# The order of the last routes in a fused attention and expert kernel: batch five's route ahead of the last residual, the list of tiles ahead of batch seven's route

### Which function is being tuned?

```python
x = x + xattn(layernorm(x), ctx, Wq, bq, Wk, bk, Wv, bv, Wo, bo)   # x: 8 x 256 x 256, ctx: 8 x 77 x 192, 16 heads
xt = layernorm(x).reshape(b * s, h)                                # 2048 tokens
logits = xt @ router_w + router_b                                  # 8 experts
probs = softmax(logits); gate = max(probs); idx = argmax(probs)
out_all = einsum('th,ehd->ted', xt, expert_w) + expert_b
y = gate * out_all[token, idx[token]]                              # one expert per token
x = x + y
```

### What was edited?

The logits of batch five (`E - 1`) move ahead of the last output product (`wo` of `L`), where two `warm` matmuls stood. Its `rank` moves ahead of batch six's transposes, with four `warm` matmuls on either side. Batch six's `rank` moves ahead of all dense products. On VectorE the route of batch five goes between the residuals of six and seven, its rows before batch six's route, and the list of tiles before batch seven's route. ScalarE takes each batch's exponentials of the logits at its own `lg` entry, and no longer all three at the last.

```diff
-        TAIL = [("x2T", E - 1, 0), ("oT", L, 0), ("oT", L, 1), ("wo", E, 0), ("aT", L, 0), ("warm", 2, 0), ("wo", L, 0),
-                ("lg", E - 1, 0), ("warm", 5, 0), ("x2T", E, 0), ("warm", 2, 0), ("x2T", L, 0), ("lg", E, 0),
-                ("lg", L, 0), ("rank", E - 1, 0), *dense(0, 1), ("rank", E, 0), *dense(1, 6), *tiles(0, ST),
-                *dense(6, U)]
+        TAIL = [("x2T", E - 1, 0), ("oT", L, 0), ("oT", L, 1), ("wo", E, 0), ("aT", L, 0), ("lg", E - 1, 0),
+                ("wo", L, 0), ("warm", 4, 0), ("rank", E - 1, 0), ("warm", 4, 0), ("x2T", E, 0), ("x2T", L, 0),
+                ("lg", E, 0), ("lg", L, 0), ("rank", E, 0), *dense(0, 6), *tiles(0, ST), *dense(6, U)]
...
-                elif kind == "lg" and n == L:
-                    for b in range(E - 1, B):
-                        exp_logits(b)
+                elif kind == "lg":
+                    exp_logits(n)
...
             divide(L)
             residual(E)
+            route(E - 1)
             residual(L)
             norm2(E)
             norm2(L)
-            for b in range(E - 1, B):
-                route(b)
-            for b in range(E - 1, L):
-                ranked(b)
-                gates(b)
-                rows(b)
+            ranked(E - 1)
+            gates(E - 1)
+            rows(E - 1)
+            route(E)
+            ranked(E)
+            gates(E)
+            rows(E)
+            tile_list(NG - 1)
+            route(L)
             gates(L)
             shares(L)
             for kind, n, i in TAIL:
                 if kind == "dense":
-                    if n == 2:
-                        tile_list(NG - 1)
                     take_dense(n)
```

### What did one profiled run look like?

One profiled execution on the slowest core, in us unless ns is written; L12 is line 12 of the kernel. 1 busy time (PEld: TensorE's weight loads), 2 busy tenths in 40 slices (PEclk: granted clock), 3 DMA queues, 4 the chain that ended last, 5 costly groups with the idle time before them and its releaser, 6 DMA issues.

```text
span 190.0 us, 4522 instructions
## 1 busy us (share of the span) xinstructions
PE 172.7 (91%) x1533; PEld 119.1 (63%) x1533; DVE 112.7 (59%) x409; ACT 80.5 (42%) x176; POOL 89.0 (47%) x129
## 2 busy tenths in 40 slices
PE   7889888999999999999999999998999089978993
PEld 2566665776876876777776676475743068756650
DVE  0394965348688768928738768147789713433433
ACT  2353356666646646646655646730300022322300
POOL 7446361500950934994870722702043005777771
PEclk9999999999999999999999999999999957999999
DMA  5999999999999961102030110200014377689800
GB/s 146 248 327 337 307 409 377 368 403 393 388 380 396 388 235 64 58 3 111 0 116 0 55 62 3 111 3 0 0 61 162 77 232 226 192 265 300 283 13 28
DMA packets 17319, 35.75 MB, mean 188 GB/s; under 512 B 3047, under 2 KB 8015, under 8 KB 17297
## 3 DMA queue, kind: packets, MB, share of 16 engines
q1 hardware_dynamic: 14320, 29.27, 45.4%
q0 software_dynamic: 2128, 5.53, 7.7%
q10 hardware_dynamic: 850, 0.68, 1.3%
HBM read 12.31 MB, written 24.07 MB: 191 GB/s over the span
## 4 chain that ended last, share of the span: by engine, by line
PE 66%; DMA 12%; DVE 9%; issue 4%; POOL 4%; ACT 3%; SPq 2%; ACTq 0%; DVEq 0%; POOLq 0%
PE s_ps L962 9%; PE bank L1012 8%; PE bank L1052 7%; PE bank L982 7%; PE bank L943 5%; PE bank L1099 4%; PE bank L1039 4%; DMA xs<-sorted_x 4%; DMA bk_sb<-in_L_xattn_bk_dram 3%; PE bank L1080 3%; PE bank L1021 3%; POOL out_dram L432 3%; PE s_ps L966 2%; DMA sorted_x<-xrow,row 2%; DMA out_dram<-ys,xs 2%
## 5 line engine op out<-in xcount | busy, mean ns | idle before, releaser
L544 ACT ACTIVATE probs<-s_ps 77x512 f32<-77x512 f32 x64 | 32.7, 590 | 21.0 <-PE s_ps L966 21.0
L645 DVE TENSOR_REDUCE smax<-bank 128x4 f32<-128x308 f32 x64 | 26.1, 471 | 14.9 <-PE bank L943 14.9
L432 POOL DMA_INDIRECT out_dram<-ys,xs x21 | 20.7, 985 | 20.8 <-DVE ys L797 14.2
L352 POOL TENSOR_TENSOR rstd<-mv,minus_half 128x2 f32<-128x2 f32 x8 | 5.8, 727 | 42.3 <-DVE mv L616 42.3
L962 PE MATMUL s_ps<-qT,kz 32*77 32x256 f32 x256 | 24.5, 389 | 0.6 <-ACT nmaxT L515 0.6
L552 ACT COPY xsT<-s_ps 128x256 f32<-128x256 f32 x21 | 7.8, 372 | 36.3 <-PE s_ps L1090 36.3
L416 POOL DMA_INDIRECT sorted_x<-xrow,row x14 | 14.2, 1014 | 15.0 <-DVE row L747 6.3
L1099 PE MATMUL bank<-we_sb,xsT 128*128 x60 | 18.1, 430 | 0.0
L797 DVE SCALAR_TENSOR_TENSOR ys<-bank,xs 128x256 f32<-128x256 f32 x15 | 7.3, 484 | 17.9 <-PE bank L1099 17.9
L982 PE MATMUL bank<-probs,vaug 77*32 77x256 f32 x256 | 17.4, 386 | 0.0
L1012 PE MATMUL bank<-xnT,wq_sb 128*128 128x256 f32 x64 | 15.4, 384 | 1.4 <-DVE smax L645 0.8
(11 more groups left out here) (154 smaller groups left out, 319.1 us busy)
## 6 DMA issues: line engine op xcount, KB each, us to landing
sorted_x<-zeros SPq DMA_DIRECT2D x11, 1542.0 KB, 23.1
xs<-sorted_x SPq DMA_DIRECT2D x21, 257.0 KB, 3.4
x_sb<-in_x_dram SPq DMA_DIRECT2D x8, 256.0 KB, 8.3
we_sb<-in_L_ffn_expert_w_dram SPq DMA_DIRECT2D x8, 256.0 KB, 5.3
we_last<-in_L_ffn_expert_w_dram SPq DMA_DIRECT2D x8, 128.0 KB, 5.3
ctx_sb<-in_ctx_dram ACTq DMA_DIRECT2D x2, 231.0 KB
out_dram<-ys,xs POOLq DMA_INDIRECT x21, 3.7
wq_sb<-in_L_xattn_Wq_dram SPq DMA_DIRECT2D x1, 256.0 KB, 5.5
```

What stands on the lines that cost most here:

```text
L432: g.indirect_dma_start(out_rows[:, :], bass.IndirectOffsetOnAxis(ap=xs[n % RING][:, TOKEN:TOKEN + 1].bitcast(U32), axis=0), ys[n % RING][: ...
L544: a.activation(probs[:, n % U].rearrange("p r s -> p (r s)"), s_ps[r][0:SK, :], ACT.Exp).then_inc(S["exp"], 1)
L645: v.tensor_reduce(smax[:, i, 4 * r:4 * r + 4], bank_of["mx", b, k][:, 0:4 * SK].rearrange("p (h k) -> p h k", k=SK), AX_X, ALU.max).then_i ...
```

### What were the times without the change?

| What | Value |
|---|---|
| time, median of 3 runs | 193.29 us |
| time of the profiled execution | 192.06 us |
| its span | 190.0 us |
| TensorE busy | 172.7 us (91% of the span) |
| VectorE, ScalarE, GpSimd busy | 112.7, 80.5, 89.0 us |
| attention output product of batch 7 (L1052) | starts 128.42, 1.99 us |
| moments of the last residual end (L616) | 132.41 |
| scatters of batches five and six start | 139.58, 140.92; 142.20, 143.46 |
| list of tiles on VectorE (L755 to L789) | 143.12 to 146.98 |
| first and last `put` start (21 of them) | 156.91, 184.97 |
| last add of the dense part ends | 187.85 |

### What happened to the run time?

The kernel now needs 2.7% less time.

The changed kernel takes 187.79 us (median of 4 runs, 187.40 to 190.59) against 193.29 us: a ratio of 0.9732, 95% interval 0.9665 to 0.9799. It is faster by 5.2 us by the ratio, and 189.5 us had been forecast. In some executions a kernel runs in a slower state, over 1.5% above its own fastest run, as the one of 190.59 us here: the ratios leave such runs out and the medians don't, so the two differ a little.

A forecast was written before the change was run, and what follows sets the result against it. The prediction took a chain through batch six's rows, scatters, landing, loads and the tile loop to bound the kernel. It passed on 2.8 us plus about half of 1.8, some 3.8 in all, forecasting 189.5 us, range 187.0 to 191.6.

The forecast's parts named there:

- What sets the end: Routing tail: batch six's rows, scatters, their landing, loads of sorted rows, then the tile loop set the end.
- The scatters and the list: Routing tail: last scatter starts 2.8 us earlier; list ready about 143.1 instead of 146.98, before the landing at 145.1.
- The cost to the last residual: Before the tail: batch five's logits delay the last output product about 0.3 us, its route holds the last residual 0.4.
- the clock is not lost: Before the tile loop: dense products last until 148.7, first transpose about 149.0, first put about 153.2 instead of 156.91.
- The sum: Whole kernel: 2.8 us from the tail plus about half of a possible 1.8 beyond it, some 3.8 us gained.
- a further 1.8: Tile loop: possible gain in us beyond the 2.8, about half passed on as puts and transfers pace the loop.
- The other side: Tail and loop: route seven behind the list delays dense products and adds, transfers absorb the earlier start; 193.5 us.

The follow-up runs named there:

- the repetition: The changed kernel run again as it is, beside the kernel before: median 188.53 us against 192.86, ratio 0.9775.

### Why was the prediction right, and which of its steps missed?

**The main cause.** SyncE starts to load the sorted rows 3.60 us earlier (20.11 instead of 23.71 us after batch seven's first reciprocal), and the tile loop behind the loads ends 5.40 us earlier. The earlier load takes two things at once. The last of the four scatters leaves 3.06 us earlier: batch six's rows are ready 1.72 us earlier, and its scatters no longer wait behind batch five's on GpSimd, which had cost 1.34. And the list of tiles ends 4.31 us earlier, 2.62 us ahead of the first load. With the earlier scatters kept and only the list put back behind batch seven's route, the first load came at 23.55 and the kernel took 192.94 us, a ratio of 1.000 to the kernel before. With batch five's part alone (its logits, route and scatters early, list and batch six as before) the load came at 21.99 and the ratio was 0.988; with the list and batch six's part, and batch five's logits and route put back, 21.16 and 0.984; with all of it 0.973. One open end is in these runs: with the list put back, the traced execution, one of the faster ones, still ended 2.36 us earlier than the kernel before though its first load had hardly moved. The rest of that run's loss may come from the clock, which was lower in six of its ten executions.

**What sets the end.** It was foretold that batch six's rows, their scatters, the landing, the loads and then the tile loop bound the kernel in this order. Up to the first load this was right, and over eight traces the first load varied between 20.11 and 23.80, while the stretch from it to the end was 36.8 to 38.1 us in all but the kernel before (38.96). Behind it the chain was another in the changed kernel: the first tile waited not for its rows but for the dense products.

**The scatters and the list.** A last scatter 2.8 us earlier was forecast, 3.06 measured. The list was forecast 3.9 us earlier and ready ahead of the landing; it came 4.31 earlier, and was ready. Both were right in kind and a little small.

**The cost to the last residual.** The logits ahead of the last output product were to delay it by 0.3 us and the residual by 0.4. Both were delayed by about 0.1: from the reciprocal, the product starts at 3.33 instead of 3.24, and the mean and variance of the last residual end at 7.33 instead of 7.23. The logits took the place of two zero matmuls that had stood there, and the route mostly that of an idle VectorE.

**The clock.** This step failed: "the clock is not lost". It was lost, only elsewhere: a mean of 0.63 of full in 140 to 144 us, under the first dense products, behind three pauses of TensorE of 1.02, 0.36 and 0.76 us among transposes and small matmuls. The six dense products took 12.25 us where they had taken 10.71 before. So the first transpose came 2.16 us earlier against the reciprocal and not 2.8, and followed the products and not its rows. The Trainium skill, "TensorE: Matmul & The Clock Gate", Part 1, says that the clock has two states, 1.2 and 2.4 GHz, that the low one is the default and that activity releases it. The traces agree: 0.50 of full clock in 152 to 156 us of the kernel before, behind 4.53 us of idle TensorE, and full clock in the same place once zero matmuls filled that idle stretch.

What the clock is worth is less sure. In the kernel before, holding it through the start of the tile loop ended the traced execution 1.17 us earlier, but the ratio of 0.9973 (0.9924 to 1.0023) doesn't tell this from nothing. With eight more zero matmuls in the changed kernel, three executions ran at full clock throughout and took 188.29 to 189.27 us, and eight executions of the changed kernel took 185.73 to 190.59. That run moved the last scatter 0.61 us later as well, so it neither shows the fall under the dense products to be free nor shows a cost. At the first put the fall does show: that came 7.72 and 7.59 us behind the first load in the changed kernel, 6.94 with the eight zero matmuls, and 8.84 with batch five's logits and route put back, where the clock fell for longer and the dense products began 0.96 us later and took 13.46 us.

**The sum.** 2.8 us and about half of a further 1.8 were passed on, 3.8 in all; measured were 5.5 us between the first medians and 4.3 between the medians of the repetition. The two terms were too small. The first load is 3.60 us earlier and not 2.8: 0.26 more from the scatters, and 0.54 as the first load now follows the last scatter's start by 4.89 us and had followed it by 5.43. The stretch from the first load to the end is 1.80 us shorter, where 1.0 was given. How much of this is the clock at the start of the loop isn't settled. Filling the idle stretch in the kernel before shortened it by 1.26 us, but the two traces of the changed kernel differ by 0.70 (37.16 and 37.86), and with batch five's part alone it was 37.96 although the clock fell there too (0.63 in 152 to 156 us). The 1.8 itself was given without its working.

The range of 187.0 to 191.6 us held 187.79 near its lower end, because the signs and the order of what releases the first load were right. It was luck that the fall of the clock, for which the sum had no term, didn't bring the time up to a visible degree. Slightly more chance had been put on a change within 2% (0.49) than on the gain of over 2% that came (0.47).

**The other side.** Route seven behind the list, the dense adds and the transfers were to bring 193.5 us at worst. The adds did not hold up the first tile: the last of the six pairs ended at 152.16, and the first tile's own result was taken at 153.06.

### What carries over to other kernels?

When two conditions release the same load, look at both before moving one. Here the scatters started 3.04 us earlier with the list put back, and the first load came only 0.16 us earlier. With batch five's part alone the load followed the list by 0.98 us; with the list early and batch five's logits and route put back, it followed the last scatter and the list had been ready for 2.7 us. Count the tail from an instruction that the change doesn't reach, as 1.3 us between the traces before and after came from ahead of it. And don't take what matmuls lose at half clock for what the kernel loses: with the clock held at the start of a loop of loads and puts, the matmuls' lead was given back in later waits, and the kernel gained at most 1.5 us and perhaps nothing.

### What did the runs show that was not expected?

- In every trace one small VectorE operation in the middle of the kernel took 1.3 to 1.9 us, where its like take 0.15 to 0.4, at 76 us in two traces and at 84 to 86 us in six (beside one of 1.31 or 1.32 us near 54 us that all have). First the timeline of the kernel before, then that of the changed kernel:

```profile
75.65 1.65 DVE L615 TENSOR_SCALAR mv<-mv 128x2 f32<-128x2 f32 x1
```
```profile
84.56 1.89 DVE L699 TENSOR_TENSOR cand<-cand,iota_e 128x16 f32<-128x16 f32 x1
```

  Where it fell at 76 us, batch seven's reciprocal came at 125.18 and 125.53, elsewhere at 125.57 to 127.22. What brings it isn't known.
- No interval between two puts was under 1.28 us and most were 1.29, so 20 of them take 25.8 us. The loop took 26.50 to 28.06 in eight traces of the same 21 tiles, with one to five intervals of 1.5 to 2.5 us at places that changed from trace to trace.
- Zero matmuls in TensorE's pauses don't reliably hold the clock: with eight more of them in the changed kernel it stayed full in three executions and fell to 0.59 in 136 to 140 us in the fourth.
- The last scatter took 4.40 us from its start to its landing in the kernel before, where four start 1.3 us apart; in three other traces it took 3.79, 3.98 and 4.50. A load of as many rows moves 257 KB. The Trainium skill, "DMA: Bandwidth & Descriptors", in the anatomy of one DMA on the gpsimd path, gives about 2.0 us fixed plus the bytes at 436 GB/s. By that an estimate for one alone would be 2.6 us. No run here shows one such scatter alone, so the two can't be compared, and for four in a row the measured times stand.
